# Spreading the software-queued gathers between two graph layers over the 98 table slots, with one copy moved from VectorE to ScalarE

**Profile.** One profiled execution on the slowest core, in us unless ns is written; L12 is line 12 of the kernel. 1 busy time (PEld: TensorE's weight loads), 2 busy tenths in 40 slices (PEclk: granted clock), 3 DMA queues, 4 the chain that ended last, 5 costly groups with the idle time before them and its releaser, 6 DMA issues.

```text
span 10328.9 us, 21781 instructions
## 1 busy us (share of the span) xinstructions
PE 475.4 (5%) x2054; PEld 224.2 (2%) x2054; DVE 2212.0 (21%) x2321; ACT 1060.5 (10%) x1579; POOL 7437.7 (72%) x7050
## 2 busy tenths in 40 slices
PE   0000000000000000000463000000000000000000
PEld 0000000000000000000121000000000000000000
DVE  5421111110001111111462222222222222222222
ACT  0010000000000000000232111110111111111110
POOL 6677777777777777776314777777777777777776
PEclk9999999999999999999786555555555555555555
DMA  3321111111111111111695222222222222222221
GB/s 84 102 53 42 37 34 37 38 38 38 38 38 38 38 38 38 38 37 36 257 384 213 64 60 58 59 61 61 61 61 61 61 61 61 61 60 61 61 61 33
DMA packets 315210, 711.76 MB, mean 69 GB/s; under 512 B 150288, under 2 KB 209117, under 8 KB 294446
## 3 DMA queue, kind: packets, MB, share of 16 engines
q0 software_dynamic: 230048, 250.74, 14.1%
q1 hardware_dynamic: 84989, 459.15, 11.6%
q10 hardware_dynamic: 144, 1.61, 0.0%
HBM read 316.82 MB, written 393.07 MB: 69 GB/s over the span
## 4 chain that ended last, share of the span: by engine, by line
POOL 64%; issue 25%; DMA 4%; another core or an unknown queue 3%; DVE 2%; ACT 0%; PE 0%; POOLq 0%; SPq 0%; ACTq 0%; DVEq 0%
POOL arena L552 63%; DMA layer_rows<-arena 4%; DVE ps L925 1%; POOL dst_score_at_starts L585 1%; POOL aggregate_nodes L552 1%; DVE dst_score_of_edge L948 0%; PE ps L816 0%; PE ps L817 0%; ACT arena L668 0%; ACT arena L703 0%; DVE arena L1066 0%; DVE arena L1088 0%; DMA attention_weights<-in_L_gnn_attn_w 0%; DMA last_dst_of_block<-dst_float 0%
## 5 line engine op out<-in xcount | busy, mean ns | idle before, releaser
L552 POOL DMA_INDIRECT arena<-layer_rows,edge_row_index x6448 | 6853.9, 1063 | 2153.5 <-issue 2098.1
L995 DVE TENSOR_TENSOR arena<-arena,ps 128x62 f32<-128x62 f32 x52 | 13.9, 268 | 3421.6 <-DMA arena<-layer_rows,edge_row_index 3421.6
L1119 DVE TENSOR_TENSOR h_nodes<-arena,ps 128x124 f32<-128x124 f32 x52 | 19.4, 373 | 2989.0 <-DMA arena<-layer_rows,edge_row_index 2989.0
L618 POOL DMA_INDIRECT y_hat_at_starts<-aggregate_nodes,start_index x98 | 96.4, 984 | 434.6 <-ACT aggregate_nodes L709 327.0
L659 ACT ACTIVATE ps<-arena 128x62 f32<-128x62 f32 x52 | 11.8, 226 | 3551.8 <-issue 3550.3
L738 ACT ACTIVATE ps<-arena 128x62 f32<-128x62 f32 x52 | 11.8, 226 | 3470.3 <-issue 1911.6
L1113 DVE TENSOR_TENSOR_SCAN ps<-arena,ps 128x2016 f32<-128x2016 f32 x52 | 226.8, 4362 | 404.2 <-issue 336.6
L816 PE MATMUL ps<-weights_a,arena 128*128 128x512 bf16 x588 | 254.5, 433 | 220.6 <-ACT arena L703 111.6
L817 PE MATMUL ps<-weights_b,arena 128*128 128x512 bf16 x588 | 246.6, 431 | 0.0
L837 PE MATMUL ps<-identity,arena 128*32 128x128 f32 x104 | 31.6, 407 | 4409.1 <-issue 3960.5
L552 POOL DMA_INDIRECT aggregate_nodes<-layer_scans,last_edge_index x196 | 189.2, 965 | 62.0 <-issue 59.1
(11 more groups left out here) (196 smaller groups left out, 2209.1 us busy)
## 6 DMA issues: line engine op xcount, KB each, us to landing
layer_rows<-arena SPq DMA_DIRECT2D x98, 2107.0 KB
arena<-layer_rows,edge_row_index POOLq DMA_INDIRECT x6448
layer_scans<-arena SPq DMA_DIRECT2D x52, 1085.0 KB
y_hat_at_starts<-zeros SPq DMA_DIRECT2D x52, 992.0 KB
arena<-y_hat_at_starts SPq DMA_DIRECT2D x52, 992.0 KB
layer_scans<-arena SPq DMA_DIRECT2D x52, 992.0 KB
even_odd_relation<-arena SPq DMA_DIRECT2D x1, 3224.0 KB
even_odd<-even_odd_relation SPq DMA_DIRECT2D x52, 62.0 KB
```

Of the source, the lines that this page charges most:

```text
L552: pool.indirect_dma_start(tile, None, table, bass.IndirectOffsetOnAxis(ap=index, axis=0)) \
```

**Timings so far.**

| | us |
|---|---|
| median of 3 runs | 10330.61 (10328.87 to 10331.94) |
| the profiled execution | 10330.13 |
| its span, from first to last instruction | 10328.9 |
| GpSimd busy | 7437.7 (72%) |
| VectorE busy | 2212.0 (21%) |
| ScalarE busy | 1060.5 (10%) |
| TensorE busy | 475.4 (5%) |

**Reference program.**

```python
h = relu(layernorm(x))
# layer 0: attention over the incoming edges
e = leaky(s_src[src] + s_dst[dst]);  ex = exp(e - segment_max(e)[dst])
x = x + segment_sum(h[src] * (ex / segment_sum(ex)[dst]))
h = relu(layernorm(x))
# layer 1: one 32x32 matrix for each of 86 relations
msg   = h[src] @ W[etype]                       # W = sum over 16 bases
x_hat = h[src] @ A1.T + A1_b
y_hat = h[dst] @ A2.T + A2_b + rel_emb[etype]
a     = tanh(relu(sum(x_hat * y_hat) / sqrt(32)))
nei   = segment_sum(a * msg)
curr  = h[src[last edge of the node]] @ self_loop_weight
x     = x + relu(where(in_degree > 0, nei + curr, 0))
```

**Modification.**

- GpSimd gathers the sums of the first 28 node columns ahead (AHEAD). The other 70 are issued two at a time in front of the first 35 scatters.
- The 98 gathers of `curr` start in front of scatter 48 (FIRST) in place of 75, one or two in front of each of the last 50 scatters.
- A chunk has SEG = 9 slots in place of 15, so that `finish(2)` to `finish(6)` stand before slots 9, 18, 27, 36 and 45, and the last chunk has 44 slots. The store of h1 stands before slot 45.
- ScalarE writes x_hat from PSUM straight to all row pairs of `tb` (a copy of 1376 elements in place of one of 32). VectorE's copy from `xs` (L1088) and the tile `xs` are gone, so its semaphore `s_ev_dve` counts three for each slot.

```diff
-        SEG = -(-J // CHUNKS // TB) * TB
+        SEG = 3 * TB
...
+        AHEAD = 2 * JQ
+        FIRST = SEG * (CHUNKS - 2) + TB
...
-                sp.wait_ge(s_ev_dve, 4 * n + 8)
+                sp.wait_ge(s_ev_dve, 3 * n + 6)
...
-            for j in range(J):
+            for j in range(AHEAD):
                 gather(agg[:, j, :], r0_d, last[:, j:j + 1], s_agg0[j // JQ])
 
             pool.wait_ge(s_zero1_d, 16 * GROUPS)
             for j in range(J):
-                if j == SEG * (CHUNKS - 2):
+                if j == FIRST:
                     pool.wait_ge(s_h1_d, 16)
-                    for i in range(J):
-                        gather(curr[:, i, :], h1_d, srclast[:, i:i + 1], s_hl)
+                for i in range(max(0, (j - FIRST) * J // (J - FIRST)), max(0, (j + 1 - FIRST) * J // (J - FIRST))):
+                    gather(curr[:, i, :], h1_d, srclast[:, i:i + 1], s_hl)
+                for i in range(AHEAD + 2 * j, min(AHEAD + 2 * j + 2, J)):
+                    gather(agg[:, i, :], r0_d, last[:, i:i + 1], s_agg0[i // JQ])
                 pool.wait_ge(s_ev_act, 6 * j + 12)
...
-                act.activation(xs[:, b, :], ps[:, 6, 0:D], ACT.Copy).then_inc(s_ev_act, 1)
+                act.activation(tb[:, b, :, D + 1:W1].rearrange("p (r a) c -> p r a c", a=2),
+                               ps[:, 6, 0:D].rearrange("p (a c) -> p a c", a=2).unsqueeze(1)
+                               .to_broadcast([P, RP, 2, HD]), ACT.Copy).then_inc(s_ev_act, 1)
...
-                        pe.wait_ge(s_ev_dve, 4 * n + q // 2 + 1)
+                        pe.wait_ge(s_ev_dve, 3 * n + q // 2 + 1)
...
-            v.memset(one[:, 14:15], 0.0).then_inc(s_ev_dve, 4)
+            v.memset(one[:, 14:15], 0.0).then_inc(s_ev_dve, 3)
...
-                v.wait_ge(s_ev_act, 6 * n + 10)
-                v.tensor_copy(tb[:, b, :, D + 1:W1].rearrange("p (r a) c -> p r a c", a=2),
-                              xs[:, b, :].rearrange("p (a c) -> p a c", a=2).unsqueeze(1)
-                              .to_broadcast([P, RP, 2, HD])).then_inc(s_ev_dve, 1)
```

More of the change, by code:

```diff
@@ L211, in build @@
         hT = take([TB, P], bf16)
-        xs = take([TB, D])
         xc = zeros[:, 0:JQ * D].rearrange("p (j c) -> p j c", c=D)
```

**Outcome.** The kernel now needs 1.8% less time.

The changed kernel takes **10140.35 us** (median of 4 runs, 10137.41 to 10141.45) against 10330.44 us before: a ratio of 0.9816 with a 95% interval of 0.9803 to 0.9828, faster by 190 us. The forecast was 10157 us, range 10138 to 10243, so the measured time lies 2.4 us above the low end. The profiled execution spans 10140.1 us against 10328.9, 188.8 us less.

What follows compares the result with a forecast made beforehand. DMA engines full of table stores bound the even slots, while gather blocks stop the slots. Last scatter at 5462.6 + 10 + 8 = 5480.6 against 5654.2, 173.6 us less, gave 10157 us, range 10138 to 10243.

Steps and rivals of the forecast that it cites:

- Bound and place of the gain: Stage between the layers: table stores bound even slots, two gather blocks stop slots for about 190 us; 173.6 us less.
- Start: Scatter 0, 6.51 us after `finish(1)` ends plus 1.10 us for ScalarE's longer copy: at 4916.5.
- Chunks with a `finish`: First five chunks of nine slots: 53.7 us each with the gap while `finish` holds VectorE, 268.5 us in all.
- Last 52 slots: Scatter 45 to scatter 97: 273.7 us at 5.374 us a slot, plus 3.9 us for the store of h1.
- Gathers and TensorE's lateness: 168 gathers beside table stores at 0.06 us, 10 us; late TensorE completions 0.1 us in each of 84 slots, 8 us.
- served between the bursts: Slots with gathers: no TensorE completion passes while GpSimd issues, 6.6 us a slot, 103 us more, 10242 us; chance 0.11.
- each gather costs its share wherever it stands: All 168 moved gathers: 1.12 us each even when spread, 188 us, so 10327 us, no change; chance 0.04.
- The delays add up: Slots with gathers: TensorE blocked in the burst and slow after each pause, 8.95 us a slot, 10440 us; chance 0.07.
- GpSimd late for `finish`: Slots 9 to 45: VectorE waits for sums, 5 us each, 25 us, 10182 us; inside the range, no separate chance.
- Layer 1 less rested: Start of layer 1: its 188 quick gathers become slow at once, 24 us; inside the range, no separate chance.
- The signs: Stage between layers: paired scatters 5.4 to 5.6 us apart, DMA above 390 GB/s, last scatter near 5480, copy 1.3 us.

Runs made afterwards that it cites:

- parts as needed: The changed kernel with TensorE waiting at each chunk start only for the parts of h that the chunk reads: 10120.54 us.
- three a slot: The changed kernel with three gathers ahead of a scatter instead of two, sums among the first 24 scatters, h1's among the last 33: 10180.81 us.
- block with pauses: The changed kernel with the h1 gathers in one block ahead of scatter 48, two GpSimd memsets after every third gather: 10165.27 us.

**Why the prediction held, step by step.**

*Bound and place of the gain*: right. The even slots are bound by stores; the two blocks of gathers were standstills. 188.8 us of the profile against 173.6 forecast, and the last scatter at 5466.2 against 5480.6. These 14.4 us split up as follows: 4.0 late at the start, 1.1 won in the chunks, 4.3 on the last slots without their gathers, 13.0 on gathers and lateness.

*Start*: 4916.5 forecast, 4920.5 in the profile, 4 us late. Six other runs with the same work ahead of slot 0 lie between 4913.6 and 4918.3, and the sums' first gather already stands 3.1 us later than before (4864.81 against 4861.72), so the 4 us are no property of the change.

*Chunks with a `finish`*: 268.5 forecast, 267.4 measured. The size was right, its reason only in part: I put the gap on VectorE's `finish`, but the run with parts as needed shows that 20 us of it are TensorE's wait for a part of h that it does not read yet. It could be read ahead of the change: in the kernel before, `finish` ends at 5159.43, and TensorE's timeline goes on right then, after 15.40 us of waiting for it, with a wait of the same form. I did not ask which part a slot needs.

```profile
5159.88 0.42 PE L797 MATMUL ps<-identity_b,arena 128*128 128x128 bf16 x2 [15.40 <-DVE arena L1066]
```

*Last 52 slots*: 273.7 us and 3.9 for the store of h1, 277.6 forecast. Measured: 278.3 us with the 98 gathers, and (5461.8 - 4918.3 - 270.2) = 273.3 us without them. So the store of h1 costs nothing that can be seen, and the gathers 5.0.

*Gathers and TensorE's lateness*: the term that was mis-sized most, 10 + 8 us forecast, some 5 measured. A gather beside the stores costs 0.05 to 0.07 us as I took it, but only where the stores are the bound, not in the chunks with a `finish`, whose gaps hide it. And the lateness exists, up to 2.4 us a bank copy, but costs nothing that shows: in the slots with sums GpSimd runs three slots in one go and pauses once, and the stores of three table buffers last just as long; in the slots with `curr` it pauses 1.9 us in each. The prediction had the number small for a reason that failed: it let GpSimd stop at each scatter and took from layer 1 that nothing would fill up at one DMA per 1.8 us. In the slots with sums nine DMAs went out at one per 1.28 us and the completions did come late. It stayed free by the three buffers, which the prediction gave as a reason too, but only just: three gathers a slot were not free. That this term came out small was partly luck.

*Rival "served between the bursts"*: its mechanism is real and its price wrong by one step. I added a burst of 3.8 us and a quickest slot of 2.82 us for **each** slot. In the slots with sums the pause is paid once in **three** slots, 4.5 us, so a slot costs 3.8 + 1.5 = 5.3 us and not 6.6; and completions do come during a burst, only late. With one more gather the same sum exceeds the stores, which the run with three a slot paid for.

*Rival "each gather costs its share wherever it stands"* fell: 1.0 us in a block, 0.07 spread. *"The delays add up"* fell: the block with pauses kept 411 GB/s. The prediction's own argument against it, that the 14 us go with the number of DMAs, is what the four rows above show. *GpSimd late for `finish`*: no such wait. *Layer 1 less rested*: it begins with 188 gathers of 944 ns, 945 before.

*The signs*: the DMA engines moved 391 GB/s between 4920 and 5480 (over 390 asked), and no bank copy of ScalarE waited over 2.4 us for nothing named (5 allowed). But the scatters with pairs of gathers stand 3.9, 3.9 and 8.1 us apart in the first 35 slots and only behind them near the 5.4 to 5.6 named, the last one came 14 us early, and the new copy took 1.40 us for 1.3.

**What stays open** is what in the chip connects GpSimd's transfers with TensorE's completions; no record names it. Shown are its condition (indirect DMAs without a break), its independence of direction, what ends it, and that the recovery grows with the row. Whether one long pause or many short ones is better, and how short a pause may be, was not measured below 1.9 us.

**What to carry to other kernels.**

Work that an engine issues in a block can stop engines that wait for nothing of it. Before moving or shortening such a block, look at what the others do in its window: here the DMA rate fell from 411 to 86 GB/s while every waiting engine named nobody. Spread such DMAs so that their burst and its pause fit into the time that the bound needs anyway; up to there they cost a sixteenth of what they cost in a block (0.066 against 1.06 us), and a third a slot cost 0.71 us more for each slot, over half of its issue time. And where engines hand over by parts, let each wait for the part that it reads, not for the last one made: this one-line wait was worth 20 us.

**What the runs showed of the hardware.**

- TensorE's completions come late while GpSimd issues indirect DMAs without a break: two slots took 45.5 and 47.6 us instead of 5.35. With 125 GpSimd memsets in 122.7 us they came in time.
- In such a row they come 1.05 to 1.40 us apart for each TensorE instruction, whatever its columns, while TensorE itself sees ScalarE's signal 0.06 us after a copy ends.
- Behind the row they need another 0.13 to 0.14 us for each of its DMAs: 3.6 us after 26, 4.9 after 38, 12.7 after 100, 14.0 after 103.
- A pause of 1.9 us in every 5.6 us restored the full rate, and scatters to HBM hold completions as gathers from it do (215 GB/s in a burst of scatters).
- 98 gathers of 128 rows of 128 B beside table stores, 405 GB/s in all, cost 0.066 us each.
- A float32 copy of 1376 elements between tiles on VectorE (1.59 us) once a slot did not lengthen GpSimd's gathers (958 against 959 ns).
